# Attention stage: scores and maxima in rings of three single PSUM banks, exponential and maximum per head, one values block in every step

### What does this kernel compute?

```python
q, k, v = ...                                  # each (b, 16, s, 16), b = 16, s = 1024
content = jnp.einsum('bhik,bhjk->bhij', q, k) / scale
offsets = jnp.clip(idx[None, :] - idx[:, None], -w, w) + w      # w = 128
rp = jnp.einsum('bhik,rk->bhir', q, Wr) + br
pos = jnp.take_along_axis(rp, jnp.broadcast_to(offsets, (b, h, s, s)), axis=-1)
attn = jax.nn.softmax(content + pos, axis=-1)
out = jnp.einsum('bhij,bhjk->bhik', attn, v)
```

### Which lines change?

PSUM is divided anew: scores and maxima have rings of three single banks each (one head's 128x512 block per bank), where they had two double banks and one double bank. ScalarE takes the exponential and VectorE the maximum for each head by itself, so each does twice as many instructions of half the size. The values blocks, which stood two in a step in steps 5 to 7 and nowhere in steps 2 to 4, stand one in each step; the ring of exponentials shrinks from 8 tiles to 4. The transposed outputs go through the table bank instead of the values bank and are copied to SBUF by ScalarE (`take_outputs`) before VectorE divides them. In the turning steps the near part of the scores comes ahead of the transposed maxima. The table has one of three places in a step (`table_place`). The semaphore waits that counted steps count heads; three short hunks that only do that, and the list of semaphores, are left out here.

```diff
--- before.py
+++ after.py
@@ -51,7 +51,7 @@
 MLEAD = 2
 RLAG = 2
 HALF = S // 2
-PTS = 8
+PTS = 4
 TGS = 4
...
@@ -772,6 +772,14 @@
 LEFT, RIGHT = range(2)
+RING = 3
+def unit(n, s, hh):
+    return (n * STEPS + s) * HP + hh
 def alternate(x, n):
     return [y for y in range(n, NTI, 2) if abs(y - x) <= 1]
...
@@ -781,8 +789,8 @@
     npairs = nb * NPR
     with ExitStack() as ctx:
         m = Pool(nc, ctx)
-        st = [m.ps(f"at_st{i}", [P, S]) for i in range(2)]
-        mx_bank = m.ps("at_mx", [P, HP * CH])
+        st = [m.ps(f"at_st{i}", [P, CH]) for i in range(RING)]
+        mx_bank = [m.ps(f"at_mx{i}", [P, CH]) for i in range(RING)]
         tab_bank = m.ps("at_tab_bank", [P, CH])
         o_bank = m.ps("at_o", [P, CH])
...
@@ -794,6 +802,7 @@
         win = [m.sb(f"at_win{i}", [P, HP, TW]) for i in range(NTI)]
         pt = [m.sb(f"at_p{i}", [P, S]) for i in range(PTS)]
         os_ = m.sb("at_os", [P, CH])
+        outs = m.sb("at_outs", [P, NTI, HP, HD + 1])
         rden = m.sb("at_rden", [P, NTI, HP])
         att = m.sb("at_att", [P, NTI, HP * HD])
         mx = [m.sb(f"at_mx_sb{i}", [P, 2, HP * NT]) for i in range(2)]
...
@@ -829,14 +838,15 @@
             return (n + 1, s + MLEAD) if s + MLEAD < STEPS else (n + 2, s + MLEAD - STEPS)
-        def values_at(s):
-            if s < 2:
-                return [(-1, STEPS - 2 + s)]
-            if s < 5:
-                return []
-            return [(0, x) for x in range(2 * (s - 5), 2 * (s - 5) + 2)] if s < 8 else [(0, s - 2)]
+        OUT = 3
+        EARLY, MID, LATE = range(3)
+        def table_place(s):
+            if s == OUT or s in TURNS:
+                return LATE
+            return MID if s - 1 == OUT or s - 1 in TURNS else EARLY
         def turns(body):
...
@@ -981,19 +991,29 @@
                 act.activation(tab[c % TGS][:, u % HP, :], tab_bank[:, 0:TW], ACT.Identity).then_inc(tab_taken, 1)
             def exp(n, s):
-                act.wait_ge(st_ready, n * STEPS + s + 1)
                 wait_pos(act, av_done, n * STEPS + s + 1 - PTS)
-                act.activation(pt[s % PTS][:], st[s % 2][:], ACT.Exp).then_inc(exp_done, 1)
+                for hh in range(HP):
+                    act.wait_ge(st_ready, unit(n, s, hh) + 1)
+                    act.activation(pt[s % PTS][:, hh * CH:(hh + 1) * CH], st[unit(n, s, hh) % RING][:], ACT.Exp)\
+                       .then_inc(exp_done, 1)
+            def take_outputs(n):
+                act.wait_ge(out_ready, n + 1)
+                wait_pos(act, att_done, n)
+                act.activation(outs[:].rearrange("p x h v -> p (x h v)"), tab_bank[:, 0:NTI * HP * (HD + 1)], ACT.Identity)\
+                   .then_inc(out_taken, 1)
             def body(n, on):
                 for s in range(STEPS):
-                    if s == 2 and on(-1):
-                        copy_o(n - 1)
-                    if s not in TURNS and on(2):
+                    if table_place(s) != LATE and on(2):
                         take_table(n + 2, s)
                     if on(0):
                         exp(n, s)
-                    if s in TURNS and on(2):
+                    if s == 1 and on(-1):
+                        copy_o(n - 1)
+                    if s == OUT and on(-1):
+                        take_outputs(n - 1)
+                    if table_place(s) == LATE and on(2):
                         take_table(n + 2, s)
             turns(body)
...
@@ -1021,7 +1041,7 @@
             def negate(n, h):
-                dve.wait_ge(mx_done, n * STEPS + (h + 1) * (STEPS // 2))
+                dve.wait_ge(mx_done, unit(n, (h + 1) * (STEPS // 2), 0))
                 wait_pos(dve, mrow_ready, n * 2 + h - 1)
                 dst = mneg[h][:].rearrange("p t (hh w) -> p hh t w", hh=HP)[:, :, :, ROW_MAX]
                 both = [mx[h][:, kh, :].rearrange("p (hh t) -> p hh t", hh=HP) for kh in range(2)]
...
@@ -1036,28 +1056,29 @@
             def normalise(n):
-                dve.wait_ge(out_ready, n + 1)
-                out = o_bank[:, 0:NTI * HP * (HD + 1)].rearrange("p (x h v) -> p x h v", x=NTI, h=HP)
-                dve.reciprocal(rden[:].unsqueeze(3), out[:, :, :, HD:HD + 1]).then_inc(rden_done, 1)
+                dve.wait_ge(out_taken, n + 1)
+                dve.reciprocal(rden[:].unsqueeze(3), outs[:, :, :, HD:HD + 1]).then_inc(rden_done, 1)
                 dve.wait_ge(rden_done, n + 1)
                 wait_pos(dve, att_stored, n * 16)
-                dve.tensor_tensor(att[:].rearrange("p x (h v) -> p x h v", h=HP), out[:, :, :, 0:HD],
+                dve.tensor_tensor(att[:].rearrange("p x (h v) -> p x h v", h=HP), outs[:, :, :, 0:HD],
                                   rden[:].unsqueeze(3).to_broadcast([P, NTI, HP, HD]), ALU.mult).then_inc(att_done, 1)
             def body(n, on):
                 for s in range(STEPS):
                     if s in TURNS and on(1):
                         set_mrow(n + 1, TURNS.index(s))
-                    if s == 4 and on(-1):
-                        normalise(n - 1)
                     p, w = max_of(n, s)
                     if on(p - n):
                         i, kh = w // 2, w % 2
-                        dve.wait_ge(mx_ready, p * STEPS + w + 1)
-                        dve.tensor_reduce(mx[i // NT][:, kh, i % NT::NT], mx_bank[:].rearrange("p (hh c) -> p hh c", hh=HP),
-                                          AX_X, ALU.max, negate=True).then_inc(mx_done, 1)
+                        for hh in range(HP):
+                            dve.wait_ge(mx_ready, unit(p, w, hh) + 1)
+                            dve.tensor_reduce(mx[i // NT][:, kh, hh * NT + i % NT:hh * NT + i % NT + 1],
+                                              mx_bank[unit(p, w, hh) % RING][:], AX_X, ALU.max, negate=True)\
+                               .then_inc(mx_done, 1)
                         if w % (STEPS // 2) == STEPS // 2 - 1:
                             negate(p, w // (STEPS // 2))
+                    if s == OUT + 1 and on(-1):
+                        normalise(n - 1)
             turns(body)
...
@@ -1079,13 +1100,14 @@
                 q, k = qs[n % NQ], ks[n % NSL]
                 if s == 0:
                     pe.wait_ge(mrow_set, n * 2 + 2)
-                wait_pos(pe, exp_done, n * STEPS + s - 1)
                 cut = len([i for i in range(half, NTI, 2) if i < jt - 1])
                 runs = [(v, ta, tb) for v, ta, tb in ((RIGHT, 0, cut), (LEFT, cut, NT)) if ta < tb]
                 for at, (v, ta, tb) in enumerate(runs):
                     for hh in range(HP):
-                        r0 = hh * HB
-                        pe.matmul(st[s % 2][:, hh * CH + ta * P:hh * CH + tb * P].rearrange("p (t c) -> p t c", c=P),
+                        r0, b = hh * HB, unit(n, s, hh)
+                        if at == 0:
+                            wait_pos(pe, exp_done, b - RING + 1)
+                        pe.matmul(st[b % RING][:, ta * P:tb * P].rearrange("p (t c) -> p t c", c=P),
                                   k[r0:r0 + ROWS, v, jt * P:(jt + 1) * P], tiles(q, r0)[:, half, ta:tb, :],
                                   start=(at == 0), stop=True, skip_group_check=True)
...
@@ -1094,25 +1116,26 @@
                 jt, half = s // 2, s % 2
                 for hh in range(HP):
                     for i in alternate(jt, half):
-                        w0, col = (jt - i + 1) * P, hh * CH + (i // 2) * P
+                        w0, col = (jt - i + 1) * P, (i // 2) * P
                         for x in (0, LO):
-                            mm = pe.matmul(st[s % 2][:, col:col + P], pos[n % NSL][:, i, hh, x + w0:x + w0 + P], ident_h[:],
-                                           start=False, stop=(x == LO), skip_group_check=True)
-                mm.then_inc(st_ready, 1)
-            def maxima_main(n, w):
+                            mm = pe.matmul(st[unit(n, s, hh) % RING][:, col:col + P], pos[n % NSL][:, i, hh, x + w0:x + w0 + P],
+                                           ident_h[:], start=False, stop=(x == LO), skip_group_check=True)
+                    mm.then_inc(st_ready, 1)
+            def maxima_main(n, w, order):
                 i, kh = w // 2, w % 2
                 q, k = qs[n % NQ], ks[n % NSL]
                 if w == 0:
                     pe.wait_ge(k_loaded[n % NSL], (n // NSL + 1) * 6 * 16)
-                wait_pos(pe, mx_done, n * STEPS + w)
                 cut = len([j for j in range(kh, NTI, 2) if j < i + 2])
                 runs = [(v, ta, tb) for v, ta, tb in ((LEFT, 0, cut), (RIGHT, cut, NT)) if ta < tb]
                 for at, (v, ta, tb) in enumerate(runs):
-                    for hh in range(HP):
-                        r0 = hh * HB
-                        pe.matmul(mx_bank[:, hh * CH + ta * P:hh * CH + tb * P].rearrange("p (t c) -> p t c", c=P),
+                    for hh in order:
+                        r0, b = hh * HB, unit(n, w, hh)
+                        if at == 0:
```

(57 more changed lines are left out.)

### Where does the old version spend its time?

The page is one execution under the profiler, slowest core; times in us unless marked ns, Lnnn a source line. Parts: engine busy times, 40 slices in busy tenths (PEclk is TensorE's granted clock), DMA queues, the critical chain, the costliest instruction groups (busy, mean ns, idle before and its releaser), DMA issues. The chain is left out here.

```text
span 6536.8 us, 143730 instructions
## 1 busy us (share of the span) xinstructions
PE 5705.4 (87%) x58240; PEld 2966.8 (45%) x58240; DVE 4488.8 (69%) x5869; ACT 4080.1 (62%) x5682; POOL 4184.5 (64%) x4596
## 2 busy tenths in 40 slices
PE   5888888876999999999999999999999999999677
PEld 3444444442444444444444444444444444444454
DVE  6888888875666666666666666666666666665899
ACT  4554554543766666666666666666666666666455
POOL 3444443445777777777777777777777777776111
PEclk8888888986999999999999999999999999999888
DMA  1122222226776777777777676677677777775332
GB/s 54 62 77 79 66 73 79 70 73 182 208 211 208 209 211 208 209 210 211 208 211 211 207 212 211 205 212 212 203 212 208 208 212 209 208 212 158 116 108 93
DMA packets 835594, 1100.96 MB, mean 168 GB/s; under 512 B 69936, under 2 KB 780660, under 8 KB 834932
## 3 DMA queue, kind: packets, MB, share of 16 engines
q1 hardware_dynamic: 834932, 1091.77, 56.0%
HBM read 568.20 MB, written 523.23 MB: 167 GB/s over the span
## 5 line engine op out<-in xcount | busy, mean ns | idle before, releaser
L1057 DVE TENSOR_REDUCE at_mx_sb<-at_mx 128x2 f32<-128x1024 f32 x2048 | 2508.4, 1225 | 1539.3 <-PE at_mx L1128 1539.3
L986 ACT ACTIVATE at_p<-at_st 128x1024 f32<-128x1024 f32 x2048 | 2097.4, 1024 | 1118.8 <-PE at_st L1099 1118.8
L962 POOL TENSOR_TENSOR at_pos<-at_win,at_one 128x384 f16<-128x384 f32 x2048 | 1694.6, 827 | 859.1 <-DMA at_win<-scr_tab 856.3
L964 POOL TENSOR_TENSOR at_pos<-at_win,at_pos 128x384 f16<-128x384 f32 x2048 | 1874.0, 915 | 160.8
L1162 PE MATMUL at_o<-at_p,at_v 128*32 128x256 f32 x16384 | 1229.7, 389 | 0.1
L981 ACT ACTIVATE at_tab<-at_tab_bank 128x384 f32<-128x384 f32 x2048 | 1004.1, 490 | 344.2 <-PE at_tab_bank L1140 313.9
L1115 PE MATMUL at_mx<-at_k,at_q 55*128 55x128 f16 (+3 forms) x6912 | 882.2, 296 | 170.5 <-DVE at_mx_sb L1057 138.4
L1099 PE MATMUL at_st<-at_ident_h,at_pos 128*128 128x128 f16 x11264 | 965.2, 219 | 0.0
L1088 PE MATMUL at_st<-at_q,at_k 55*128 55x512 f16 (+3 forms) x6912 | 841.7, 295 | 0.0
L1140 PE MATMUL at_tab_bank<-at_wt,at_q 51*128 51x384 f16 x2048 | 675.0, 330 | 140.7 <-ACT at_tab L981 110.8
L1099 PEld LDWEIGHTS at_st<-at_ident_h,at_pos 128*128 128x128 f16 x11264 | 748.1, 98 | 21.7 <-issue 3.7
(11 more groups left out here) (184 smaller groups left out, 6322.9 us busy)
## 6 DMA issues: line engine op xcount, KB each, us to landing
scr_tab<-at_tab SPq DMA_DIRECT2D x1024, 384.0 KB, 3.6
at_win<-scr_tab SPq DMA_DIRECT2D x1024, 384.0 KB, 4.2
at_k<-scr_k SPq DMA_DIRECT2D x768, 64.0 KB, 3.0
scr_v<-pj_vp SPq DMA_DIRECT2D x32, 1024.0 KB, 5.3
at_v<-scr_v SPq DMA_DIRECT2D x128, 256.0 KB, 3.1
pj_xl<-in_x SPq DMA_DIRECT2D x32, 512.0 KB, 6.2
scr_x<-pj_xb SPq DMA_DIRECT2D x32, 512.0 KB, 3.0
at_q<-scr_q SPq DMA_DIRECT2D x256, 64.0 KB
```

Of the source, the lines that this page charges most:

```text
L962: pool.tensor_tensor(part[:, 0:TW], src[:], one[:].to_broadcast([P, TW]), ALU.mult).then_inc(tab_hi, 1)
L964: pool.tensor_tensor(part[:, LO:WW], src[:], part[:, 0:TW], ALU.subtract).then_inc(tab_lo, 1)
L986: act.activation(pt[s % PTS][:], st[s % 2][:], ACT.Exp).then_inc(exp_done, 1)
L1057: dve.tensor_reduce(mx[i // NT][:, kh, i % NT::NT], mx_bank[:].rearrange("p (hh c) -> p hh c", hh=HP), AX_X, ALU.max, negate=True).then_in ...
```

### What were the times without the change?

| what | value |
|---|---|
| time before, median of 3 runs | 6538.88 us (6530.51 to 6547.08) |
| span of the profiled execution, which is its own time too | 6536.8 us |
| TensorE matmul busy, share of the span | 5705.4 us, 87% |
| VectorE, ScalarE, GpSimd busy | 69%, 62%, 64% |
| attention, 1000 us from 3000 to 4000: TensorE busy | 930.39 us |
| same stretch: VectorE, ScalarE, GpSimd busy | 628.21, 693.84, 783.95 us |
| same stretch: granted TensorE clock, DMA share | 1.00, 0.71 |

### What happened to the run time?

New time over old: 0.9641, so faster.

The changed kernel takes 6303.35 us (median, 6300.54 to 6308.36) against 6538.24 us: a ratio of 0.9641, 95% interval 0.9629 to 0.9653, 235 us less. The attention stage, from its first scores matmul to its last, went from 4480.3 to 4259.3 us: 221 of the 230 us by which the two profiled executions differ (6536.8 and 6306.6 us) lie in it, and the rest ahead of it, as its first scores matmul starts at 1562 us instead of 1572. A pass of 16 steps went from 35.11 to 33.35 us.

What follows compares the result with a forecast made beforehand. The prediction took TensorE's in-order stream and its waits to bound the attention stage: 16 x (1.82 + 0.1) = 30.7, plus 1.06 and 2 x 0.4, is 32.6 us a pass; 2.4 us less in 128 passes gives 6,230 us, range 6,080 to 6,480.

Steps and rivals of the forecast that it cites:

- the waits for the maxima tile would go: TensorE's maxima in the attention stage: three banks remove most waits, second head needing only the first head's reduction of the step before.
- a wait seen as 0.61 us in one step: Attention stage before the change: TensorE waits 0.61 us in one step of the pass for VectorE's maximum, which lasts 1.23 us.
- ScalarE's exponential of one head at 0.6 us: ScalarE's 512-wide exponential: estimated 0.6 us, interpolated between 490 ns for 384 and 1024 ns for 1024 elements.
- two of them and the table's copy would take ScalarE 1.7 us a step: ScalarE's work in a step: to grow from 1.51 to about 1.7 us, staying under a step.
- two maxima VectorE 1.4 us: VectorE's maxima in a step: to grow from 1.23 to an estimated 1.4 us, staying under a step.
- An ordinary step at 1.82 + 0.1 = 1.92 us: Each of a pass's 16 attention steps: 1.82 us without the maxima wait plus 0.1 us added waiting, 30.7 us in all.
- The step of 1.82 us: A step before the change, 3006.87 to 3008.69, with exactly one values block, taken as free of the maxima wait.
- The 0.1 us for the smaller scores ring: Waiting added to each step: the second head's scores need the first head's exponential, ending about when the values block does.
- The outputs at 1.06 us a pass: The outputs in the attention stage: 1.06 us added to each pass on top of the 16 steps.
- The transposed maxima at 2 x 0.4 us: The transposed maxima in the attention stage: 2 x 0.4 us added to each pass on top of the 16 steps.
- the wait for the negated maxima: TensorE's wait of 0.21 us, which the scores' near part was to fill.
- The strongest way to be slower: Smaller scores ring ties TensorE to ScalarE: 1.7 us plus 0.67 idle, 2.37 us a step, about 6,910 us; slower 0.12.

### Why was the prediction right, and what in its sum was not?

**The main cause.** The maxima got a third bank, and with it the waits of TensorE's maxima for VectorE's reduction are gone (131.7 us of weight loads and 27.9 us of matmuls in 1000 before). With the maxima tile alone put back into the changed kernel it took 6498.6 us, 195 us more than 6303.4; with reduction per head kept and only the banks dealt four to the scores and two to the maxima it still took 6480.8 us. The full gain needs the rest of the change too: the new place of the values blocks, the outputs' way through the table bank and the order in the steps. The four kernels that show it: before 6538.2 us (6536.3 in the runs beside the next two); the rings of three put into it alone, 6437.7, 99 us less; the rest of the change alone, 6504.9, 31 us less; both, 6303.4. 99 and 31 make 130, and both together give 235: about 105 us appear only in combination. With the rings in place, the values blocks and the outputs moved without the new order bring 13 us (6425.0 against 6437.7), and the new order 122 more (6303.4).

**How the maxima tile held the steps.** A step with the wait, in the timeline of the kernel before:

```profile
3003.37 0.39 PE L1115 MATMUL at_mx<-at_k,at_q 55*128 55x384 f16 x4
...
3003.70 0.28 PE L1128 MATMUL at_mx<-at_pos,at_ident_h 128*128 128x128 f16 x2
...
3004.02 1.23 DVE L1057 TENSOR_REDUCE at_mx_sb<-at_mx 128x2 f32<-128x1024 f32 x1 [0.70 <-PE at_mx L1128]
...
3005.30 0.10 PEld L1115 LDWEIGHTS at_mx<-at_k,at_q 55*128 55x128 f16 x2 [0.15 <-DVE at_mx_sb L1057]
```

From maxima to maxima this loop takes 3005.30 - 3003.37 = 1.93 us: 0.33 to the near part, 0.32 to VectorE's start, 1.23 for the reduction, 0.05 back. Each of its terms waits for the one before, so with one tile the maxima of two steps cannot come closer. They never do: over 1600 steps of the kernel before, the shortest distance from one step's first maxima matmul to the next one's is 1.93 us, and in the changed kernel it is 1.45. With three banks the loop is cut. The same places in the changed kernel:

```profile
3020.82 0.28 PE L1151 MATMUL at_mx<-at_pos,at_ident_h 128*128 128x128 f16 x2
...
3021.09 1.29 DVE L1075 TENSOR_REDUCE at_mx_sb<-at_mx 128x1 f32<-128x512 f32 x2 [0.62 <-PE at_mx L1151]
...
3022.31 0.52 PE L1138 MATMUL at_mx<-at_k,at_q 55*128 55x512 f16 x2
```

Both heads' maxima start at 3022.31, before the second reduction ends at 3021.09 + 1.29 = 3022.38, and they wait for nothing: the second head needs only the first reduction.

**Why the parts need each other.** With three banks for the scores, the second head's scores need the first head's exponential of the step before (596 ns). A values block of 0.57 us between them covers most of it. In the kernel before with the rings alone, two steps of a pass have no such block before the next scores, and the two heads' scores started 0.62 and 0.70 us apart there instead of together. But this is the smaller part: steps 2 to 7 took 14.17 us with the rings alone, 14.02 with a values block in every step and the old order, and 13.62 in the changed kernel (14.35 before). The larger part is the turning steps. Steps 14 and 15 took 4.97 us before, 5.05 with the rings alone and 5.06 with all but the new order, so the rings gave nothing where TensorE waited for the negated maxima and for the table bank; with the new order they took 4.53 us. The other way round, with the rest alone, steps 8 to 13 took 12.03 us, 2.01 each, about what the loop with the maxima tile allows. So the change is no sum of parts: put back singly, the maxima tile cost 195 us, the values blocks 169 and the order in the steps 122, together 486 for a change worth 235. Of the 169 us, 115 go with the outputs' way through the table bank and the new order (steps 3 and 4 took 4.93 us without a values block, against 4.03 with the rings alone). TensorE's open wait for ScalarE's copy of the outputs, 14.8 us in 28 passes, is part of it; the rest was not traced.

**The steps of the prediction.** The time was forecast as 6,230 us, in a range of 6,080 to 6,480, and measured as 6303 us: the direction and the range held, and the gain was 235 us where 310 were forecast.

- That the waits for the maxima tile would go: right, as told above. That the freed time would come from a wait seen as 0.61 us in one step: too narrow a reading. In 264 of 457 steps the weight loads of the maxima waited, 131.7/264 = 0.5 us each time, mostly under matmuls that still counted as busy, and only 27.9 us of 1000 showed as idle matmul time. What the tile cost was the loop of 1.93 us, of which the forecast named the 1.23 us of the reduction alone.
- ScalarE's exponential of one head at 0.6 us: right, 596 ns. That two of them and the table's copy would take ScalarE 1.7 us a step, and two maxima VectorE 1.4 us: too high. The two instructions of a pair overlap, and the busy times are (521.8 + 236.0)/480 = 1.58 us and 617.4/480 = 1.29 us. That both stay under a step held.
- An ordinary step at 1.82 + 0.1 = 1.92 us: the total came out (steps 8 to 13 average 11.51 / 6 = 1.92), its parts were not shown. The step of 1.82 us, from 3006.87 to 3008.69, was taken as one without the wait for the maxima tile. The trace speaks against that: its maxima start at 3007.24, 0.05 us behind the end of the reduction (3005.96 + 1.23 = 3007.19), and 1.93 us behind the maxima of the step before, at 3005.31.

```profile
3005.31 0.40 PE L1115 MATMUL at_mx<-at_k,at_q 55*128 55x512 f16 x2
3005.96 1.23 DVE L1057 TENSOR_REDUCE at_mx_sb<-at_mx 128x2 f32<-128x1024 f32 x1 [0.71 <-PE at_mx L1128]
3007.24 0.40 PE L1115 MATMUL at_mx<-at_k,at_q 55*128 55x512 f16 x2
```

It was short as a step with four near matmuls; in the changed kernel those with eight take 0.2 us more than those with four, and the six steps averaged 1.97 us before. The 0.1 us for the smaller scores ring can be seen, in the second head alone. The first head's scores begin 0.57 to 0.58 us behind the values in both traces. In eight of the 16 steps of the changed kernel the second head's start 0.14 us behind them; in the same steps they start together before the change and in the kernel with four and two banks. A pair of scores matmuls there spans 0.52 us instead of 0.39, here before and after:

```profile
3017.53 0.39 PE L1088 MATMUL at_st<-at_q,at_k 55*128 55x512 f16 x2
```

```profile
3000.99 0.52 PE L1110 MATMUL at_st<-at_q,at_k 55*128 55x512 f16 x2
```

Whether that delay lengthens the step was not isolated; in the kernel with four and two banks, where it is gone, the missing maxima bank covers what that would give.
- The outputs at 1.06 us a pass: right in size. Steps 3 and 4 take 2.63 + 2.29 = 4.92 us, 1.08 over two ordinary steps.
- The transposed maxima at 2 x 0.4 us: this is the term that was mis-sized. Steps 6, 7, 14 and 15 take 2.40 + 2.29 + 2.35 + 2.18 = 9.22 us, 1.54 over four ordinary steps. The difference of 0.74 us a pass is 95 us in 128 passes, and it is what stood between the forecast pass of 32.6 us and the measured 33.35. The term held the matmuls and left out the one table bank behind them, as TensorE's timeline of the changed kernel shows:

```profile
3014.40 0.39 PE L1171 MATMUL at_tab_bank<-at_ident_h,at_mneg 128*128 128x128 f16 x4
...
3015.83 0.33 PE L1163 MATMUL at_tab_bank<-at_wt,at_q 51*128 51x384 f16 x1
...
3016.17 0.43 PE L1138 MATMUL at_mx<-at_k,at_q 55*128 55x384 f16 x4
3016.74 0.33 PE L1163 MATMUL at_tab_bank<-at_wt,at_q 51*128 51x384 f16 x1
3017.01 0.39 PE L1151 MATMUL at_mx<-at_pos,at_ident_h 128*128 128x256 f16 x2
```

The bank goes from the transposed maxima to the late table and, after ScalarE's copy, to the next step's table: from the main part of the next block's maxima to its near part pass 0.84 us, where the step that starts at 3019.98 needs 0.53 (3020.29 to 3020.82). A second table bank was not tried, so that reading stays one of the trace. The near part of the scores, put ahead of the transposed maxima, covers the wait for the negated maxima only in part: 8.0 us of 1000 stand open in the changed kernel, 27.7 with the order put back, and 11.3 before.

- The strongest way to be slower, in which ScalarE's longer work with its idle pieces would set the step at 2.37 us: it did not come. ScalarE's idle pieces were room, not part of a loop; it was busy 770 of 1000 us. With the rings alone and the old values blocks the kernel was faster than before as well, 6437.7 us.
- The sum took the parts as independent, one wait at a time. For either half of the change alone it would have missed: the rings by themselves brought 99 us, and the rest by itself 31.

### What carries over to other kernels?

For a buffer that one engine fills and another empties, add up the loop from fill to fill (here 0.33 + 0.32 + 1.23 + 0.05 = 1.93 us) and compare it with the mean step: when they are about equal, the buffer is the bound even where few waits show. A ring that lets a block depend on the piece before the last one cuts the loop, while halving the pieces in two banks brought about 18 us of 195. Banks taken from another ring shorten its slack: look what work stands between producer and consumer in every step, and size a gain by the mean over all kinds of steps, with the turns and their shared bank added in full.

### What did the runs show of the hardware?

The division of the outputs reads 128x256 elements. Before, it read them from PSUM and only the reciprocals from SBUF; in the changed kernel it reads both from SBUF, behind ScalarE's copy. By line, all executions (duration in ns, min/median/max), first before and then after:

```profile
L1044 DVE TENSOR_TENSOR at_att<-at_o,at_rden x128: 423/424/425, 1621.2 to 6057.3; 128x256 f32<-128x256 f32 x128
```

```profile
L1063 DVE TENSOR_TENSOR at_att<-at_outs,at_rden x128: 424/758/1180, 1609.3 to 5826.5; 128x256 f32<-128x256 f32 x128
L1060 DVE RECIPROCAL at_rden<-at_outs x128: 241/243/254, 1609.0 to 5826.2; 128x16 f32<-128x16 f32 x128
```

The same instruction that took 423 to 425 ns now takes from 424 to 1180 ns, while the reciprocal, with one input in SBUF, keeps its time. GpSimd's two instructions of 829 and 920 ns, which read SBUF, run during 82% of the time from 3000 to 4000 us. The Trainium skill, page "SBUF — State Buffer", section "Who interferes with whom", says that a VectorE instruction with two inputs in SBUF contends with a GpSimd instruction that reads SBUF. The trace agrees: 424 ns against a median of 758. The negated maxima, also with two inputs in SBUF, show the same, and they stand before TensorE's turn. They did so before the change too (192/195/952 ns):

```profile
L1048 DVE TENSOR_TENSOR at_mneg<-at_mx_sb x256: 192/196/953, 1542.6 to 5797.0; 128x8 f16<-128x8 f32 x128
```

Of these 256, the 118 beside which GpSimd ran nothing took at most 196 ns, and the 121 that took over 3% more than the shortest had GpSimd busy beside them for 98% of their time.

Halving an instruction that reads PSUM adds 2 x 596 - 1024 = 168 ns to ScalarE's durations and 2 x 685 - 1225 = 145 ns to VectorE's, and less to the time that the engine is occupied, as the pair overlaps: the busy time of a step grew from 1.02 to 1.09 us and from 1.23 to 1.29 us.
